# A four-layer gated transformer with ternary layers: first stage reordered, ternary rounding in two passes, averages on GpSimd, norms moved into their neighbours' stages

### What does this kernel compute?

```python
def bitnet_linear(x, W, b):
    w_scale = jnp.maximum(jnp.mean(jnp.abs(W)), 1e-05)
    qW = jnp.sign(W) * (jnp.abs(W) > 0.5 * w_scale).astype(W.dtype)
    i_scale = jnp.maximum(jnp.max(jnp.abs(x)), 1e-08) / 127.0
    qx = jnp.clip(jnp.round(x / i_scale), -128.0, 127.0)
    out = jnp.einsum('...i,oi->...o', qx, qW) * (w_scale * i_scale)
    return out + b
vis = bitnet_linear(dinov2_features, W_d2v, b_d2v)
image_embeds = bitnet_linear(vis, W_img, b_img)
fused = bitnet_linear(text_embeddings, W_txt, b_txt)
for Wa, ba in ((W_att0, b_att0), (W_att1, b_att1)):
    kv = bitnet_linear(image_embeds, Wa, ba)
    k = jnp.concatenate([kv, kv], axis=-1)
    attn = jax.nn.softmax(jnp.einsum('bse,bpe->bsp', fused, k) * inv_sqrt_e, axis=-1)
    fused = fused + 0.1 * jnp.einsum('bsp,bpe->bse', attn, k)
avg_img = jnp.mean(image_embeds, axis=1, keepdims=True)
concatenated = jnp.concatenate([fused, jnp.broadcast_to(avg_img, (b, s, e))], axis=-1)
h = jax.nn.relu(bitnet_linear(concatenated, W_f1, b_f1))
return bitnet_linear(h, W_f2, b_f2)
...
x = x + jnp.tanh(g_xattn[0]) * _L0_xattn_ref(_layernorm(x, axis=-1), ctx_768, ...)
x = x + jnp.tanh(g_ffn[0]) * _L0_ffn_ref(_layernorm(x, axis=-1), ...)
```

### What does the change do?

- Layer 0's first stage: the diagonal matrix that spread a peak is gone, and TensorE multiplies the peak, broadcast, with the identity. One of eight roundings of each layer goes from ScalarE to GpSimd. Weight sums are taken later, and that of `f1` by VectorE in place of ScalarE. The context comes in one block per pair.
- Averages of the images are no longer reduced by VectorE in the first stage; GpSimd adds halves in a tree during the attention rounds.
- Ternary weights are rounded in two passes of up to 1024 columns, in place: scaled so that float16 keeps no fraction, and clipped.
- Attention rounds: one copy in place of two, four additions of halves in place of sixteen.
- Row norms run in the stage that follows them, two small stages are merged into others, and the last layer rounds in one pass.

```diff
+class RowNorm:
+
+
+    SIGNALS = ("var", "std", "norm", "turned", "act_took", "dve_took", "row_chain")
...
+    def vector(self, dve):
+        c, link = self.c, chain(dve, self.linked)
+        mv, rstd = c.ln_mv[:, 0, :], c.ln_rstd[:, 0:1]
+        link(dve.bn_stats(c.ln_stats[:, 0, :], self.src))
+        dve.bn_aggr(mv, c.ln_stats[:, 0, :]).then_inc(self.var_ready, 1)
+        dve.wait_ge(self.std_ready, 1)
+        link(dve.reciprocal(rstd, rstd))
+        dve.tensor_scalar(self.dst, self.src, mv[:, 0:1], rstd, ALU.subtract, ALU.mult).then_inc(self.normed, 1)
+        dve.wait_ge(self.normed, 1)
+        if self.into is not None:
+            gate, row_gain, row_bias = self.into
+            xn, x = self.dst, c.x[:, 0, :]
+            link(dve.tensor_tensor(xn, xn, c.row(row_gain)[0:S], ALU.mult))
+            if row_bias is not None:
+                link(dve.tensor_tensor(xn, xn, c.row(row_bias)[0:S], ALU.add))
+            link(dve.scalar_tensor_tensor(x, xn, gate[0:S], x, ALU.mult, ALU.add))
+        if self.dst_t is not None:
+            dve.wait_ge(self.turned, 2)
+            dve.tensor_copy(self.dst_t[:, 1, :], c.psum[:, 1, 0:S]).then_inc(self.dve_took, 1)
+
+    def scalar(self, act, first=True):
+        c = self.c
...
+    def tensor(self, pe):
+        c = self.c
+        keep(c, pe, 6, 10)
+        pe.wait_ge(self.var_ready, 1)
+        keep(c, pe, 6, 10)
+        pe.wait_ge(self.std_ready, 1)
+        keep(c, pe, 6, 8)
+        pe.wait_ge(self.normed, 1)
+        if self.dst_t is None:
+            keep(c, pe, 6, 8)
+            return
...
-def spread_peak(c, dve, link, pe_done, count, own, diagonal, diag_ready, amax, bank=SIDE):
-
-    dve.tensor_scalar(diagonal, c.ident[:, :], own, None, ALU.mult).then_inc(diag_ready, 1)
-    dve.wait_ge(pe_done, count)
-    link(dve.tensor_reduce(amax, c.psum[:, bank, SPREAD], AX.X, ALU.max))
+def spread_peak(c, pe, own, bank=SIDE):
+
+    return pe.matmul(c.psum[:, bank, SPREAD], own.broadcast_to([P, P]), c.ident[:, :], start=True, stop=True)
 
...
-    MIX = ["dve", "act", "dve", "act", "dve", "act", "dve", "dve"]
+    MIX = ["dve", "act", "dve", "pool", "dve", "act", "dve", "dve"]
...
-                dve.tensor_reduce(tops[0:CH0, p:p + 1], c.l0_ctx_t[0:CH0, :, 2 * p * M:2 * (p + 1) * M], AX.XY,
+                dve.tensor_reduce(tops[0:CH0, p:p + 1], c.l0_ctx_t[0:CH0, p], AX.XY,
                                   ALU.max, apply_absolute_value=True).then_inc(ctx_peaked, 1)
...
-            link(dve.tensor_scalar(sc[:, 3:5], sc[:, 3:5], 1.0 / 16.0, None, ALU.mult))
-            vis.peak(dve, tops, 3, 0)
-            vis.peak(dve, tops, 3, 1)
+            for p in range(2, 4):
+                for o in range(2):
...
-            rounds(key, 6, 7)
+            dve.tensor_reduce(x_own[0:S], c.xn_all, AX.XY, ALU.max, apply_absolute_value=True).then_inc(own_ready, 1)
+            chain_of("x", ["txt"], lambda: rounds(key, 6, 7))
             dve.wait_ge(prods_ready, 3)
-            for p in range(PAIRS):
-                at = slice(2 * p * M, 2 * (p + 1) * M)
-                if p % 2 == 1:
-                    key.take(c, dve, "dve", p, 1)
-                dve.tensor_reduce(c.l0_avg[:, :, 2 * p:2 * p + 2],
-                                  big[:, :, at].rearrange("p k (b m) -> p k b m", m=M), AX.X, ALU.add)\
-                   .then_inc(averaged, 1)
+            key.take(c, dve, "dve", 1, 1)
+            dve.wait_ge(c.landed["weights_f"], 16)
+            dve.tensor_reduce(c.t_sums[:, 5:6], raw["f1"], AX.X, ALU.add, apply_absolute_value=True)\
+               .then_inc(f1_summed, 1)
+            key.take(c, dve, "dve", 3, 1)
             dve.wait_ge(totals, 4)
-            dve.wait_ge(averaged, PAIRS)
-            link(dve.tensor_scalar(flat(c.l0_avg), flat(c.l0_avg), 1.0 / M, None, ALU.mult))
             scales(5, 7, 2).then_inc(scaled, 1)
...
             vis.take(c, act, "act", 2, 0)
-            sum_of("txt", "att0", "att1")
             vis.take(c, act, "act", 2, 1)
             vis.take(c, act, "act", 3, 0)
             vis.take(c, act, "act", 3, 1)
+            sum_of("txt", "att0", "att1")
             act.wait_ge(inv_ready, 2)
...
+                for o in range(2):
+                    img.take(c, act, "act", p, o)
             act.wait_ge(c.landed["weights_f2"], 16)
             sum_of("f2")
-            for p in range(2, 4):
-                for o in range(2):
-                    img.take(c, act, "act", p, o)
-            act.wait_ge(c.landed["weights_f"], 16)
-            sum_of("f1")
             act.wait_ge(inv_ready, 3)
...
+            vis.round(c, pool, "pool", 3)
             pool.wait_ge(scaled, 1)
-            round_weights(pool, link, raw["img"], signs["img"], win["img"], raised).then_inc(small_signs, 1)
+            round_weights(pool, link, raw["img"], signs["img"], win["img"]).then_inc(small_signs, 1)
             pool.wait_ge(inv_ready, 2)
+            img.round(c, pool, "pool", 3)
             pool.wait_ge(scaled, 2)
...
         link = chain(pool, pool_large)
-        link(round_weights(pool, link, raw["f2"], signs["f2"], win["f2"], raised))
-        round_weights(pool, link, raw["f1"], signs["f1"], win["f1"], raised).then_inc(c.large_done, 1)
+        link(round_weights(pool, link, raw["f2"], signs["f2"], win["f2"]))
+        round_weights(pool, link, raw["f1"], signs["f1"], win["f1"]).then_inc(c.large_done, 1)
+        images = big[:, :, :].rearrange("p o (b m) -> p (o b) m", m=M)
+        n = M
+        while n > 1:
+            at = n - n // 2
+            link(pool.tensor_tensor(images[:, :, 0:n // 2], images[:, :, 0:n // 2], images[:, :, at:n], ALU.add))
+            n = at
+        pool.tensor_scalar(flat(c.l0_avg), images[:, :, 0], 1.0 / M, 1.0, ALU.mult, ALU.mult)
 
...
-def round_weights(eng, link, w, out, inverse, raised):
-
-    width = raised.shape[1]
+def round_weights(eng, link, w, out, inverse):
+
+    width = 1024
     for lo in range(0, w.shape[1], width):
-        hi = min(lo + width, w.shape[1])
-        t = raised[:, 0:hi - lo]
-        link(eng.tensor_scalar(t, w[:, lo:hi], inverse, MAGIC, ALU.mult, ALU.add))
-        link(eng.tensor_scalar(t, t, MAGIC + 1.0, MAGIC - 1.0, ALU.min, ALU.max))
-        last = eng.tensor_scalar(out[:, lo:hi], t, -MAGIC, 1.0, ALU.add, ALU.mult)
-        if hi < w.shape[1]:
+        t = w[:, lo:min(lo + width, w.shape[1])]
+        link(eng.tensor_scalar(t, t, inverse, 1.0 / UNIT, ALU.mult, ALU.min))
+        last = eng.tensor_scalar(out[:, lo:lo + t.shape[1]], t, -1.0 / UNIT, 1.0, ALU.max, ALU.mult)
...
             add_halves(0)
             for i in range(N + 3):
-                if i + 1 < N:
-                    add_halves(i + 1)
+                if i in (1, 7, 11):
+                    add_halves((1, 7, 11).index(i) + 1)
                 if i < N:
                     dve.wait_ge(scores, i + 1)
                     dve.tensor_reduce(a.peak[:, i:i + 1], c.psum[0:S, S0[i % 2], 0:M], AX.X, ALU.max,
@@ -954,10 +932,8 @@
                     dve.wait_ge(turned, j + 1)
                     if j >= 2:
                         dve.wait_ge(mixed, j - 1)
-                    bank = c.psum[:, T0[j % 2], :]
-                    dve.tensor_copy(a.attn_t[0:KEYS0, j % 2, 0:2, :],
-                                    bank[0:KEYS0, 0:2 * S].rearrange("p (n s) -> p n s", s=S))
-                    dve.tensor_copy(a.attn_t[0:LAST, j % 2, 2, :], bank[0:LAST, 2 * S:3 * S]).then_inc(taken, 1)
+                    dve.tensor_copy(a.attn_t[0:KEYS0, j % 2], c.psum[0:KEYS0, T0[j % 2], 0:3 * S]
+                                    .rearrange("p (n s) -> p n s", s=S)).then_inc(taken, 1)
                 if i >= 3:
...
-    with c.stage("l2_null", "null_set") as (block, (null_set,)):
-        @block.tensor
-        def _(pe):
-            keep(c, pe, 7, 8)
...
+    def null_and_mask(dve):
+        dve.memset(a.mask[:, 0:1], 0.0)
+        dve.memset(a.exp[:, :, KEYS:], 0.0)
+        dve.tensor_scalar(a.mask[:, 1:KEYS], c.mask8, 1.0, -MASKED, ALU.subtract, ALU.mult)
+        dve.tensor_copy(a.k_t[:, :, 0:1], spread(c.col("null_k"), INNER // P).rearrange("p a b -> p b a"))
...
-    layer_norm(c, "l2_ln_out", c.xn, c.xn, into=(gate, "L2_xattn_g_out", None))
+    c.out_norm = RowNorm(c, c.xn[:, 0, :], c.xn[:, 0, :], into=(gate, "L2_xattn_g_out", None))
...
-    with c.stage("l3_rows", "masks", "scaled") as (block, (masks, scaled)):
-        @block.tensor
...
+    def masks(dve, link):
+        link(dve.tensor_scalar(a.text, c.text8, 0.25, None, ALU.mult))
+        dve.tensor_scalar(a.mask, c.mask8, -MASKED, MASKED, ALU.mult, ALU.add)
+        link(dve.tensor_scalar(a.masked, c.ident[0:S, 0:S], a.text, None, ALU.mult))
...
+    c.out_norm = RowNorm(c, c.xn[:, 0, :], c.xn[:, 0, :], into=(gate, "L3_xattn_g_norm_out", "L3_xattn_b_norm_out"))
...
-    h_qt = wk.take(NF2, S, dt=BF16)
...
 
             link(dve.tensor_reduce(am, xn, AX.X, ALU.max, apply_absolute_value=True))
```

(121 more changed lines are left out.)

210 lines of the change are left out of this document (92 added, 118 removed).

### What does the profiler show before the change?

One profiled execution on the slowest core, in us unless ns is written; L12 is line 12 of the kernel. 1 busy time (PEld: TensorE's weight loads), 2 busy tenths in 40 slices (PEclk: granted clock), 3 DMA queues, 4 the chain that ended last, 5 costly groups with the idle time before them and its releaser, 6 DMA issues. The chain is left out here.

```text
span 447.2 us, 8514 instructions; the slowest of 8 cores (437.4 to 447.2 us)
## 1 busy us (share of the span) xinstructions
PE 377.3 (84%) x2998; PEld 287.4 (64%) x2998; DVE 286.8 (64%) x1163; ACT 201.7 (45%) x469; POOL 81.1 (18%) x132
## 2 busy tenths in 40 slices
PE   1787567998687998989889999998998686999884
PEld 0553334886386887854468999535467656986773
DVE  4779874998846899967544996441654546906043
ACT  1186976874439649314543201324642433221531
POOL 1013605870000000000130000000781735000000
PEclk9999576999978999999999999989999898999997
DMA  8998032019980466491000189993000000000000
GB/s 183 324 322 266 6 88 103 0 36 333 326 273 1 179 235 245 177 348 43 0 1 1 35 303 325 343 343 155 2 3 2 0 1 1 2 1 1 0 4 9
DMA packets 6211, 56.17 MB, mean 126 GB/s; under 512 B 1128, under 2 KB 1592, under 8 KB 2712
## 3 DMA queue, kind: packets, MB, share of 16 engines
q1 hardware_dynamic: 6168, 55.62, 37.2%
HBM read 55.52 MB, written 0.10 MB: 124 GB/s over the span
## 5 line engine op out<-in xcount | busy, mean ns | idle before, releaser
L152 PE MATMUL psum<-ident_b,ones_b 128*128 128x128 bf16 x961 | 66.5, 228 | 12.4 <-PEq L93 5.9
L152 PEld LDWEIGHTS psum<-ident_b,ones_b 128*128 128x128 bf16 x961 | 60.0, 102 | 19.7 <-issue 8.6
L1280 PEld LDWEIGHTS psum<-xn_t,slots 128*128 128x128 f32 x544 | 65.2, 194 | 1.8
L1280 PE MATMUL psum<-xn_t,slots 128*128 128x100 f32 x544 | 65.0, 276 | 0.0
L1298 PE MATMUL psum<-slots,work 128*100 128x256 f32 x208 | 52.5, 396 | 6.8 <-ACT work L1335 3.2
L1564 POOL TENSOR_SCALAR work<-work 100x362 f32<-100x362 f32 (+1 forms) x24 | 14.5, 617 | 213.0 <-DVE work L1631 212.5
L1298 PEld LDWEIGHTS psum<-slots,work 128*100 128x100 f32 x208 | 33.6, 173 | 17.9 <-issue 5.0
L1990 DVE SCALAR_TENSOR_TENSOR work<-work 128x128 f32<-128x128 f32 x200 | 43.3, 284 | 0.1
L282 ACT ACT_TABLE_LOAD x20 | 25.7, 1283 | 17.6 <-PEq L93 17.4
L499 PE MATMUL psum<-work 128*128 128x361 f16 (+1 forms) x96 | 26.0, 435 | 5.4 <-ACT slots L478 3.0
L1679 ACT ACTIVATE work<-psum 128x100 f32<-128x100 f32 (+5 forms) x41 | 15.3, 421 | 22.7 <-PE psum L205 22.7
(11 more groups left out here) (398 smaller groups left out, 735.9 us busy)
## 6 DMA issues: line engine op xcount, KB each, us to landing
slots<-in_f_experts SPq DMA_DIRECT2D x8, 2048.0 KB, 11.5
slots<-in_f_experts SPq DMA_DIRECT2D x8, 1536.0 KB, 7.7
slots<-in_l SPq DMA_DIRECT2D x2, 2048.0 KB, 13.2
slots<-in_f SPq DMA_DIRECT2D x2, 2048.0 KB, 13.5
slots<-in_l SPq DMA_DIRECT2D x1, 4074.0 KB, 23.1
ctx_all_t<-in_l SPq DMA_DIRECT2D x1, 2624.0 KB, 22.1
ctx_all_t<-in_ctx_t SPq DMA_DIRECT2D x4, 541.5 KB, 9.5
slots<-in_w SPq DMA_DIRECT2D x1, 2048.0 KB, 24.2
```

What stands on the lines that cost most here:

```text
L152: pe.matmul(c.psum[:, bank, 0:P], c.ones_b[:, :], c.ident_b[:, :], start=True, stop=True)
L1280: last = pe.matmul(c.psum[:, bank, j * S:(j + 1) * S], w[:, k, (f0 + j) * P:(f0 + j + 1) * P], c.xn_t[:, k, :], start=(k == 0), stop=(k == ...
```

### What were the times without the change?

| | before |
|---|---|
| time, median of 3 runs | 449.83 us (446.07 to 449.92) |
| time of the profiled execution | 449.01 us |
| its span on the slowest core (core 2) | 447.2 us |
| spans of all cores | 437.4 to 447.2 us |
| granted TensorE clock, mean of a core | 0.926 to 0.950 |
| busy: TensorE | 377.3 us (84%) |
| busy: VectorE | 286.8 us (64%) |
| busy: ScalarE | 201.7 us (45%) |
| busy: GpSimd | 81.1 us (18%) |
| read from HBM | 55.52 MB |

### Did it help?

Change in run time: +6.5%.

| | before | after |
|---|---|---|
| time, median | 449.45 us (446.07 to 449.92, 4 runs) | 477.97 us (477.38 to 478.19, 4 runs) |
| ratio to before | | 1.065, 95% interval 1.060 to 1.070 |
| span on the slowest core (core 2 in both) | 447.2 us | 475.8 us |
| granted TensorE clock, mean of a core | 0.926 to 0.950 | 0.903 to 0.924 |
| busy: VectorE | 286.8 us | 281.9 us |

The kernel is 6.5% slower. VectorE has less to do, and GpSimd's busy time has nearly doubled, though it makes two passes over each ternary weight where it made three. To find where the time went, the same marks are read from core 2 of both timelines: the first instruction of the attention rounds, the first of layer 0's feed-forward, and so on.

The account below looks back on a forecast made before the run. The prediction took the first stage as bound by VectorE, in steps ScalarE feeds, and the rounds as filled by TensorE too. Its gains, 2 + 2 + 2 + 0.5 + 5 + 1.5 = 13 us, gave 436.8 us from 449.83, range 430 to 444.

Parts of the forecast that it names:

- The step that failed: Attention rounds: GpSimd's halved rounding passes and the tree of averages should end before the rounds do; no time was given.
- The way to the other side: Attention rounds: GpSimd's tree takes 35 us, outlasts them, holds the feed-forward's first maximum about 16 us: 453 us; slower 0.03.
- neither sentence: The forecast's sentences that GpSimd's passes and tree should end before the rounds, and that the tree might outlast them (453 us).
- The first stage, 6 us forecast: First stage, bound by VectorE in steps ScalarE feeds: three gains of about 2 us each.
- The three mechanisms: First stage: six scaled-identity builds dropped, ScalarE's queue shortened, four image averages replaced by one weight sum; about 2 us each.
- The rounds, 0.5 us forecast: Attention rounds: VectorE loses small work, 0.25 us of copy per round, but TensorE's matmuls fill the 1.9 us too; 0.5 us.
- The stage boundaries and the last layer, 5 + 1.5 us forecast: Behind the rounds: eight boundaries go, about 5 us; last layer: ScalarE's 1.24 us pass vanishes with a hand-over, 1.5 us.

### Why was the prediction wrong?

**The outcome and its cause.** 436.8 us with a range of 430 to 444 was forecast, and 477.97 us was measured. The main cause is the choice of operations in GpSimd's new rounding passes: (multiply, minimum) and (maximum, multiply) take 3.7 us for 128 x 1024 where (multiply, multiply) and (minimum, maximum) take 1.1 us. With nothing but these pairs exchanged the kernel took 434.86 us, 43.1 us less than the kernel after and 3.1% less than the kernel before. With them exchanged in layer 0 alone it took 453.20 us. So layer 0's passes make up some 25 us: they and the tree of averages behind them hold the end of the attention rounds. Layer 3's weights make up some 18 us: their passes share GpSimd with the softmax scaling of layer 2's attention. There TensorE waits, and the rest of its work slows: its busy time in that stretch went from 113.9 to 124.6 us for nearly the same matmuls, with a granted clock of 0.88 in place of 0.99. With the pairs exchanged it was 111.5 us at 1.00.

**The step that failed.** It was "GpSimd's halved rounding passes and the tree of averages must end before the rounds do, and they should". It counted the passes and gave the new ones no price. The operations of a pass had changed with their number, and no row of the kernel before had the new ones; at the old pace, 0.6 to 0.7 us for 512 columns, the step would have held. At 3.64 to 3.83 us for 1024 columns the twelve passes over the feed-forward weights `f1` and `f2` take 44 us in place of the 14 us that they take with the pairs exchanged. They ended at 109.5 us, 10.8 us behind VectorE's last work of the rounds, with the tree still to come. The trace before did hold a warning: two single multiplications of 100 x 512 took 1.57 us each on GpSimd, over twice the weight passes of the same width. From the timeline of GpSimd before:

```profile
373.81 1.57 POOL L2265 TENSOR_SCALAR work<-rows 100x512 f32<-100x512 f32 x1
```

The cause could have been looked for there.

**The way to the other side.** The forecast named GpSimd's tree, which adds 16 x 360 elements, as the strongest risk: at 6 ns an element, 453 us. The engine and the stage were right, the piece of work was wrong. No row gave the 6 ns; an addition of two inputs of 100 x 256 took 0.72 us on GpSimd before, 2.8 ns an element, and the tree took 13.3 us, 2.3 ns an element. Without the tree the kernel took 465.79 us, so it is the smaller part of layer 0's loss, and with quick passes it ends eight us before the rounds do. Layer 2's attention, nearly half of the loss, was in neither sentence: of layer 3's weights the forecast says nothing, while their passes are interleaved with work that is on the path.

**The first stage, 6 us forecast.** The stretch to the rounds fell by 7.5 us, from 71.5 to 64.0 us. The three mechanisms were right. Spreading a peak became shorter: from the last peak over the context to the first rounding it took 2.1 us and now 1.5 us. The idle time of VectorE ahead of the first layer's maxima, which wait for ScalarE, fell from 3.5 to 0.3 us where 2 us were forecast. Four averages of 6.5 us went, and the reduction of 4096 columns that came took 4.41 us for an estimate of 4.6. But three terms were not forecast, and they cancel in part, so it is partly luck that the sum came near. The context's blocks brought 1.9 us: the last peak over it began at 13.67 us and not at 15.55. VectorE's fifteen roundings took 12.45 us in place of 9.55, with GpSimd now at work beside them. And some 2 us were lost at the stage's end, where TensorE and ScalarE with the text's projection now come last and VectorE is idle for 3.7 us in place of 1.4.

**The rounds, 0.5 us forecast.** TensorE does bind them: score matmuls stood 1.9 us apart before and after, although VectorE's rounds became lighter. Hardly anything was gained. With the pairs exchanged the slowest core took 36.8 us for them and before 36.2 us; the one core of each kernel that had a granted clock of 1.00 took 33.9 and 34.1 us.

**The stage boundaries and the last layer, 5 + 1.5 us forecast.** In the kernel with the pairs exchanged the part from the norm behind layer 0's attention to the end is 7.6 us shorter than before on the slowest core (321.8 and 314.2 us). That is near the sum, but the clock helped. Layer 2's attention gives 2.9 us of it there; between cores of granted clock 1.00 it went from 118.4 to 117.1 us, 1.3 us. A rough estimate of the boundaries at equal clock, from such pairs of cores for three stretches (layer 0's experts, layer 2's and layer 3's attention) and from core 2 for the stretch up to the last row maximum, is 0.1 + 1.3 + 1.1 + 1.7 = 4.2 us for the 5.

The last layer, from its row maximum to the last update of `x`, went from 13.15 to 12.50 us on the slowest core, 0.65 us and not 1.5. The timeline of VectorE with the pairs exchanged, the norms run on without a boundary:

```profile
415.00 0.43 DVE L300 BATCH_NORM_STATS2 ln_stats<-x 100x6 f32<-100x256 f32 x1
...
416.65 0.42 DVE L2324 TENSOR_REDUCE work<-xn 100x1 f32<-100x256 f32 x1
...
429.15 0.48 DVE L2343 SCALAR_TENSOR_TENSOR x<-psum,work,x 100x256 f32<-100x256 f32 x1 [3.66 <-PE psum L2396]
```

ScalarE's pass of 1.24 us is gone, but the last eight matmuls took 1.84 us, for 1.08 us before. The stretches that hold them (length, TensorE busy, granted clock, DMA share, GB/s) are, with the pairs exchanged,

```profile
427.20:429.10 1.90, 1.84 (x8) 0.58 0.00 0
```

and before,

```profile
443.10:444.20 1.10, 1.07 (x8) 1.00 0.00 0
```

At 0.58 the engine runs mostly at the lower of its two levels, 1.2 GHz; at 1.00 it has 2.4 GHz. Eighteen fillers with gaps stand ahead of them where there were twenty-two. That alone does not decide it: with the same eighteen fillers four of the eight cores had the full clock back, as core 7 (timeline of TensorE, pairs exchanged):

```profile
421.68 1.08 PE L2396 MATMUL psum<-ctx_all_t,work 128*100 128x256 f16 x8 [0.48 <-ACT work L2361]
```

On these four the last layer took 11.4 us; before, the five cores with that clock took 13.0 to 13.2 us, so the forecast of 1.5 us was right for them. What sets a core on one side or the other stays open.

Taken together, the kernel with the pairs exchanged gained 15 us against a forecast of 13: the forecast gains were there in the main, with a share of clock and of unforecast terms in the sum. They were hidden by 43 us that the same change had added on an engine that was idle for most of the kernel before.

### What carries over to other kernels?

Price a pass on GpSimd by its very pair of operations, and measure one that no row has: fewer passes can cost three times as much. Behind a single multiplication write (multiply by 1.0) as the second operation (1.13 in place of 2.85 us), and clip as (minimum, maximum); a maximum followed by a multiplication is slow as well (3.64 us). Work on a side engine that is interleaved with steps of the path, or that ends a stage, is on the path as soon as it becomes longer than the gap it fills. When TensorE is made to wait in short gaps, look at its granted clock too: its own work can lose more than the waits.

### What did the runs show of the hardware that was not expected?

- GpSimd's `tensor_scalar` on 128 x 1024 float32 has three paces: 1.04 to 1.23 us for (add, mult), (mult, add), (mult, mult) and (min, max); 2.77 to 2.85 us for one operation; 3.63 to 3.83 us for (mult, min), (mult, max), (min, mult), (max, mult) and (max, min). The Trainium skill, GPSIMD Engine Reference, § Engine selection, calls one-input elementwise work there "roughly line-rate". The first pace agrees, with 1.0 to 1.2 ns a column; the two others, measured here on the same shape, are some 2.6 and 3.4 times that.
- The size of the numbers does not matter to these two slow forms: at 2^-24 and at 1 the means of the first and the second pass were 3731 and 3636 ns.
- TensorE's granted clock in layer 2's attention was 0.88 to 0.91 on all cores in the kernel after, where core 2's TensorE waited for GpSimd seven times (9.4 us in all, 3.20 us the longest), and 0.99 to 1.00 on all cores with the quick pairs.
- VectorE's roundings of 722 columns were slowed while GpSimd worked beside them. The five on 96 partitions took 594 to 597 ns before, with GpSimd idle, and 575 to 1199 ns after; the longest of the ten on 128 partitions went from 1036 to 1680 ns. The Trainium skill, SBUF — State Buffer, § Who interferes with whom, says that the two engines share a pair of ports, and that a VectorE instruction in a two-port mode and one of GpSimd shut each other out for a whole instruction. That VectorE was slowed agrees with a shared port, and no run here isolates it. That one shuts the other out for a whole instruction does not show in the trace: GpSimd's first rounding lasted from 16.87 to 19.66 us, if its span is taken as it stands, and two of VectorE's began and ended within it, one of them slowed and the next at full pace (0.58 us). Single instructions from the timeline after:

```profile
16.87 2.79 POOL L451 TENSOR_SCALAR work<-ctx_all_t,work 96x722 f16<-96x722 f32 x1 [14.63 <-DVE work L593]
17.32 1.20 DVE L451 TENSOR_SCALAR work<-ctx_all_t,work 96x722 f16<-96x722 f32 x1
18.44 0.58 DVE L451 TENSOR_SCALAR work<-ctx_all_t,work 96x722 f16<-96x722 f32 x1
```

  From all instructions of that line, after (duration min/median/max in ns):

```profile
L451 DVE TENSOR_SCALAR work<-slots,work x10: 579/809/1680, 29.7 to 52.3; 128x722 f16<-128x722 f32 x10
L451 DVE TENSOR_SCALAR work<-ctx_all_t,work x5: 575/596/1199, 16.8 to 20.0; 96x722 f16<-96x722 f32 x5
...
L451 POOL TENSOR_SCALAR work<-slots,work x2: 2122/2460/2798, 29.7 to 46.3; 128x722 f16<-128x722 f32 x2
```

  GpSimd's own rounding, a single operation, took 2.1 to 2.8 us for 722 columns; one of ScalarE's took 0.90 us.
